# Where TensorE places a step's output matmuls in the inner head groups of an attention block: behind each step's scores

### What does this kernel compute?

```python
def _attention(x, Wqkv, Wproj, bproj):
    ...
    scores = jnp.einsum('bhqd,bhkd->bhqk', q, k) * scale
    causal = jnp.tril(jnp.ones((t, t), bool))
    scores = jnp.where(causal, scores, -jnp.inf)
    attn = jax.nn.softmax(scores, axis=-1)
    out = jnp.einsum('bhqk,bhkd->bhqd', attn, v)
    ...
```

### Which lines change?

In groups 0 to 6, in every block but those that close a chunk, the product of the first earlier step stands between the scores of the two new steps, and that of the second behind them. Both products stood behind both score steps before. The last group and the closing blocks (4 of the 20 in a group) keep the old order. Nothing else differs.

```diff
             def body(g, u, after, more):
                 for b in range(1, L.NB + 1):
                     share = None if more else L.projected(b)
+                    single = more and b - 1 not in L.last_block
                     if share and b == L.NB:
                         for t in range(KT):
                             project(g, *share, t)
@@ -1519,8 +1520,11 @@
                             if not after:
                                 pe.wait_ge(ones_ready, 1)
                             scores(g + 1, 1 - u, s - L.NS, between)
-                    for s in (2 * b - 2, 2 * b - 1):
-                        product(g, u, s, more)
+                        if single:
+                            product(g, u, s - 2, more)
+                    if not single:
+                        for s in (2 * b - 2, 2 * b - 1):
+                            product(g, u, s, more)
```

### What did one profiled run look like?

One profiled execution on the slowest core, in us unless ns is written; L12 is line 12 of the kernel. 1 busy time (PEld: TensorE's weight loads), 2 busy tenths in 40 slices (PEclk: granted clock), 3 DMA queues, 4 the chain that ended last, 5 costly groups with the idle time before them and its releaser, 6 DMA issues.

```text
span 2188.5 us, 30720 instructions
## 1 busy us (share of the span) xinstructions
PE 2140.5 (98%) x11326; PEld 1441.3 (66%) x11326; DVE 1288.8 (59%) x2872; ACT 928.9 (42%) x1780; POOL 951.9 (43%) x380
## 2 busy tenths in 40 slices
PE   6999999999999999999999999999999999999999
PEld 5888885454445455444554544678888888888887
DVE  4777876777777777777777756695312222122122
ACT  2111114566566565666566566435322222222222
POOL 2001006979889697997979884660000000000000
PEclk9999999999999999999999999999999999999999
DMA  6538348136252343625135223595201011011010
GB/s 231 211 135 293 135 154 192 37 85 130 65 127 49 91 101 69 141 54 126 41 92 123 65 74 98 188 329 185 76 31 58 1 58 58 1 58 47 12 39 20
DMA packets 129309, 223.28 MB, mean 102 GB/s; under 512 B 8574, under 2 KB 26054, under 8 KB 128968
## 3 DMA queue, kind: packets, MB, share of 16 engines
q1 hardware_dynamic: 108568, 180.43, 30.3%
q10 hardware_dynamic: 20592, 40.90, 5.0%
HBM read 146.31 MB, written 74.98 MB: 101 GB/s over the span
## 4 chain that ended last, share of the span: by engine, by line
PE 86%; DVE 8%; issue 2%; POOL 2%; DMA 1%; ACT 1%; SPq 0%; DVEq 0%; POOLq 0%; ACTq 0%; PEldq 0%
PE p_acc L1975 16%; PE m_hid L1961 16%; PE st L1445 12%; PE acc L860 12%; PE o_ps L1462 11%; PE mx L1425 11%; PE r_ps L1469 3%; DVE part L1305 2%; POOL psum_k L1202 2%; DVE unused L1301 2%; PE r_ps L1483 1%; PE acc L836 1%; PE misc L814 1%; PE tp L824 1%; PE mx L1498 1%
## 5 line engine op out<-in xcount | busy, mean ns | idle before, releaser
L1244 ACT ACTIVATE prob<-st 128x512 f32<-128x512 f32 (+3 forms) x1280 | 608.1, 543 | 389.8 <-PE st L1445 371.8
L1202 POOL TENSOR_TENSOR psum_k<-psum_k,prob 128x2048 f32<-128x2048 f32 (+1 forms) x150 | 662.6, 4417 | 20.1 <-ACT prob L1244 4.9
L1305 DVE TENSOR_REDUCE part<-mx 128x1 f32<-128x512 f32 x707 | 455.0, 683 | 88.1 <-PE mx L1425 86.6
L1445 PE MATMUL st<-q_st,k_st 98*128 98x512 f32 (+3 forms) x1280 | 484.6, 391 | 3.2 <-PE r_ps L1469 1.4
L1425 PE MATMUL mx<-k_st,qx_st 96*128 96x512 f32 (+3 forms) x1196 | 467.4, 407 | 13.8 <-DVE part L1305 3.8
L1862 DVE TENSOR_TENSOR m_g_lo<-m_g,m_g_hi 128x512 fp32r<-128x512 f32 x128 | 88.6, 692 | 479.6 <-ACT m_g_hi L1779 479.4
L1445 PEld LDWEIGHTS st<-q_st,k_st 98*128 98x128 f32 x1280 | 242.0, 189 | 186.5 <-issue 104.0
L1425 PEld LDWEIGHTS mx<-k_st,qx_st 96*128 96x128 f32 x1196 | 224.3, 189 | 168.2 <-DVE part L1305 101.2
L1301 DVE CUSTOM_DVE_ANT_0 unused<-mx,mask_row 128x512 bf16<-128x512 f32 (+2 forms) x489 | 228.0, 486 | 128.8 <-PE mx L1425 125.0
L1772 ACT ACTIVATE m_g<-m_hid,vcol 128x512 f32<-128x512 f32 x128 | 88.2, 689 | 471.3 <-PE m_hid L1961 471.3
L1462 PE MATMUL o_ps<-prob,v_sb 128*32 128x512 f32 (+3 forms) x2560 | 281.6, 545 | 0.7 <-POOL prob L1185 0.7
(11 more groups left out here) (186 smaller groups left out, 2576.3 us busy)
## 6 DMA issues: line engine op xcount, KB each, us to landing
k_st<-qk_scratch SPq DMA_DIRECT2D x96, 256.0 KB, 8.1
qx_st<-qk_scratch SPq DMA_DIRECT2D x96, 256.0 KB, 4.9
q_st<-qk_scratch SPq DMA_DIRECT2D x96, 256.0 KB
qk_scratch<-st_hi ACTq DMA_DIRECT2D x16, 1024.0 KB, 4.2
qk_scratch<-st_lo ACTq DMA_DIRECT2D x16, 1024.0 KB, 6.8
xs<-in_x_dram SPq DMA_DIRECT2D x8, 1024.0 KB, 8.8
v_sb<-v_scratch SPq DMA_DIRECT2D x8, 1024.0 KB, 16.3
o_scratch<-o_sb SPq DMA_DIRECT2D x32, 256.0 KB, 2.3
```

Source lines behind the costliest of these rows:

```text
L1202: nc.gpsimd.tensor_tensor(dst, src, prob[:, s % BUF, :, m:], ALU.add).then_inc(pool_added, 1)
L1244: nc.scalar.activation(prob[:, s % BUF, h, m:], st[n % RING][:, m:], ACT.Exp, scale=SCALE).then_inc(exp_done, 1)
L1305: nc.vector.tensor_reduce(most, bank[:, 0:w], AX.X, ALU.max).then_inc(mx_free, 1)
L1445: nc.tensor.matmul(st[n % RING][:, m:], k_st[u][0:MROWS, h, kt * P:(kt + 1) * P], q_st[0:MROWS, pos % 2, h, m:], start=True, stop=True).th ...
```

### How fast was the old version?

| what | value |
|---|---|
| time, median of 3 | 2183.54 us (2181.78 to 2183.62) |
| profiled execution: its time, its span | 2190.59 us, 2188.5 us |
| granted TensorE clock, mean | 0.995 |
| TensorE busy, of the span | 2140.5 us (98%) |
| VectorE / ScalarE / GpSimd busy | 1288.8 / 928.9 / 951.9 us |
| 500 to 600 us, in the attention: PE / DVE / ACT / POOL busy | 98.19 / 72.88 / 58.25 / 89.59 us |
| 1000 to 1100 us, the same | 98.45 / 75.31 / 62.53 / 92.27 us |

### What was predicted before the run?

TensorE's ring waits bound the blocks, then GpSimd in the long chunks. 0.7 us there plus 1.2 in short chunks is 1.9 a group, 13 over seven: 2183.5 - 13 = 2170.5, predicted as 2171 us, between 2156 and 2183.

### Faster or slower?

Change in run time: -0.14%.

| | before | after |
|---|---|---|
| time, median | 2184.39 us (2181.37 to 2191.01) | 2181.98 us (2179.00 to 2185.15) |
| ratio, 95% interval | | 0.9986 (0.9980 to 0.9993) |
| profiled execution, its span | 2188.5 us | 2181.4 us |

The change made the kernel 0.14% faster by the ratio and 2.4 us by the two medians, where 13 us were forecast.

The account below looks back on a forecast made before the run.

Parts of the forecast that it names:

- the gain in an ordinary block: Attention blocks on TensorE: of a mean 0.75 us ring wait 0.2 stays, less 0.25 for the added passage; 0.3 us gained.
- the price of the passage: One more way into and out of the products: 0.1 us drain, 0.1 unhidden score weight load, a little at entry; 0.25.
- all 112 blocks were priced alike: TensorE alone would gain 0.3 us in each of 7 x 16 = 112 blocks, 34 us.
- the term of 1.2 us a group for the four blocks of the short chunks: The four changed blocks in the short chunks keep their 0.3 us each, 1.2 us a group.
- The other term, 0.7 us for the two long chunks: 16-step and 12-step chunks: GpSimd's masks and sums gate the last products, so 12 blocks give about 0.7 us, not 3.6.
- what GpSimd takes: GpSimd, next limit after TensorE, adds almost without pause through the 16- and 12-step chunks, cutting their 3.6 us to 0.7.
- no gain in the 12-step chunk: GpSimd is full through the 12-step chunk; with the 16-step chunk it can give only about 0.7 us a group.

### Why was the prediction right in direction and wrong in size?

The change put the product of the first of two earlier steps between the scores of two new steps, in 16 of the 20 blocks of each of seven head groups. The forecast was 2171 us, 13 us faster, within 2156 to 2183; the kernel went from 2184.39 to 2181.98 us, ratio 0.9986 (0.9980 to 0.9993).

**Main cause of the small gain.** In the four blocks behind each chunk's end, the new order pushes VectorE's normalisation of the finished chunk out from under the products and into the next block's scores. It ended 0.36 us ahead of those scores before and 1.22 us into them after. With the old order put back in these four blocks alone, the kernel took 2172.82 us, ratio to the kernel before 0.9940 (0.9920 to 0.9960), and a group came down from 128.97 us to 127.78: 1.90 us under the kernel before, the size that was forecast, though from 12 blocks a group and not from 16, so that this match is partly luck. With GpSimd's load halved, so that nothing of it is hidden, the new order in those four blocks costs 1.78 us a group (128.50 against 126.72), 12 us over seven groups. All of it is lost in the blocks right behind the four, which take 0.44 to 0.56 us longer each; the four themselves take the same or 0.1 us less.

**Right on average: the gain in an ordinary block.** It was put at 0.3 us: waits for banks that are given back when the burst of scores and maxima items is split, less the price of a second passage, TensorE's way from the scores into the products and back. With GpSimd's load halved and the normalisation blocks left in the old order, the 12 other blocks gained 2.87 us a group (129.59 to 126.72), 0.24 each on average, from nothing to 0.58.

**Nearly right: the price of the passage.** It was put at 0.25 us. With GpSimd's sums halved and VectorE's reductions cut to 64 columns, hardly anything was left for the change to give back, and it made the kernel 19.4 us slower (2083.87 to 2103.22 us); one block took 6.16 us where it took 5.84, and ten of the 12 blocks without a normalisation were longer by 0.28 to 0.34. The Trainium skill, TensorEngine Tiling (Array Packing), Key Properties, says that changing the tiling mode drains TensorE. The trace is in keeping with it and does not prove it: scores load 98 x 128 weights, products 128 x 32 ones, and behind the products no score weight was loaded until 0.84 us after the last product load ended. How much of the 0.32 us is that drain and how much the first load, which nothing hides, was not measured apart.

**Wrong: all 112 blocks were priced alike.** This is the step that failed. 0.3 us was multiplied by 16 blocks a group, as if VectorE had only reductions in its queue; in the sum it is the term of 1.2 us a group for the four blocks of the short chunks that changed, two of which hold a normalisation. Measured, the 8-step chunk gained 0.46 us and the 4-step chunk lost 0.56, so the term came to a loss of 0.1 and not a gain of 1.2. The other term, 0.7 us for the two long chunks, came out near, at 0.8, but by luck: it was put down to GpSimd alone, and there too normalisations took their part. Four of the 16 also hold a normalisation of 1.7 us, placed by the program's order behind the block's last maxima item, and that item now comes behind the first product. The gain on TensorE's side was thus not 34 us but 7.6: 1.09 us a group with GpSimd's load halved in both orders.

**Wrong in size: what GpSimd takes.** The forecast let GpSimd's chain of sums and masks turn 34 us into 13. It does gate in the new order: at the end of the 16-step chunk the last product waited 0.68 us and started 0.1 us behind GpSimd's mask, and the pause of 1.14 us in its chain was gone. But there was little to take: halving its load gave the new order 0.47 us a group, 3.3 us over seven, and the old order 0.09 us a group (ratio of whole executions 0.9999, 0.9987 to 1.0012). With the old order back in the four normalisation blocks it takes more, 1.06 us a group (127.78 against 126.72).

**Right by accident: no gain in the 12-step chunk.** It took 38.78 us before and after. The forecast, too, left little for the long chunks, but because of GpSimd. With GpSimd's load halved it was still 38.78; with the old order in its one normalisation block it fell to 38.52, and with both to 38.32. So the displaced normalisation ate most of the four other blocks' gain, and GpSimd would have taken 0.20 of what is left.

The sum as measured, a group: 2.87 us gained in 12 blocks, 1.78 lost by the four, 0.47 kept by GpSimd, leaves 0.62; with the 0.09 by which GpSimd already held the old order it is the 0.71 read from the traces before and after, 5.0 us over seven groups. One stretch shows the loss by itself: from the end of the seventh group's 8-step chunk to the end of the last group's 16-step chunk only one block has the new order, a normalisation block, and it got 0.54 us longer (57.28 to 57.82; this is within the 5.0). Whole executions differ by 2.4 us in their medians, and by 3.1 by the ratio, with an interval from 1.5 to 4.4.

### What carries over to other kernels?

Before an instruction is moved in one engine's stream, list everything that the other engines do in program order behind what now comes later, not only the work that the move is meant to help: here normalisations that had just fitted into a gap cost more than half of what twelve good blocks gained. Splitting a burst that waits for a short ring does pay, but it buys each wait with a passage, so it is worth doing only in blocks whose waits are clearly longer than the 0.3 us that the passage cost here. And when a second engine is nearly full, measure its hold by halving its load in both the old and the new order; here it was busy for 37.94 of the 39.08 us of a 12-step chunk, and held the old order by 0.09 us of 129.68 a group.

### What did the runs show of the hardware?

The granted clock of TensorE falls now and then in the middle of dense work. Windows of the trace before, for stretch C of two groups with the same instructions and, first, for what stands ahead of the slower one (columns: window, its length, busy time of PE, PEld, DVE, ACT, POOL with instruction counts, granted clock, DMA share, GB/s):

```profile
535.16:574.24 39.08, 38.66 (x235) 19.68 (x230) 29.68 (x78) 24.08 (x49) 37.94 (x13) 1.00 0.07 19
574.24:601.23 26.99, 26.33 (x166) 12.68 (x162) 19.41 (x45) 15.04 (x33) 20.18 (x10) 0.94 0.52 114
...
838.21:863.63 25.42, 24.87 (x166) 12.44 (x162) 19.33 (x45) 15.05 (x33) 20.18 (x10) 1.00 0.55 121
```

A mean granted clock of 0.94, between full speed at 2.4 GHz and the lower level of 1.2, comes with 1.57 us more; TensorE was busy 98% of the stretch in both, and 38.66 of the 39.08 us ahead of the slower one. Four stretches of the trace before are longer by this much, none between 404 and 1240 us in the trace after, where 375 to 400 us has a mean of 0.79. Beyond 404 us it fell at different places in the two executions, and what brings it about stays open. It is part of why the profiled executions differ by 7.1 us where the medians differ by 2.4.

VectorE's reduction of a 128 x 512 tile from PSUM takes 0.68 us, two in a row took 1.28, so a queue of them goes at 0.60 us each. The Trainium skill, VectorE: DVE Perf Modes, in the section on the TRN2 errata, gives 120 cycles and one for each element from PSUM at 0.96 GHz, an estimate of 0.66 us; the trace is 4% above it for one by itself. The ring of three banks went at that pace: two waiting maxima items were loaded 0.60 us apart (750.53 and 751.13 us after the change). Cut to 64 columns a reduction took 0.23 us, and a group got 13.75 us shorter (129.59 to 115.84).
